# One block for the choice of tokens and the feed-forward products of the routed stage

**Trace summary.** How to read it: one execution, slowest core, us unless ns; L and a number is a source line. 1 busy time by engine, 2 the same in 40 slices (tenths; PEclk the granted TensorE clock), 3 DMA queues, 4 the chain that set the end, 5 groups by cost and what they waited for, 6 DMA issues and landing times. The chain is left out here.

```text
span 1880.8 us, 89026 instructions; the slowest of 8 cores (1867.3 to 1880.8 us)
## 1 busy us (share of the span) xinstructions
PE 1609.2 (86%) x38761; PEld 1041.4 (55%) x38761; DVE 703.5 (37%) x2448; ACT 477.1 (25%) x2090; POOL 485.9 (26%) x941
## 2 busy tenths in 40 slices
PE   4788254838999989999999989999999999999898
PEld 2355123415666666666666666666666666666632
DVE  6445557842333323323233323233332333333243
ACT  3234133002222222222222222222222222222254
POOL 0000104124143232332331413323323324141010
PEclk9589655558999999999999999999999999999899
DMA  1000000120000000000000000000000000000100
GB/s 30 1 1 2 5 1 11 13 36 9 9 8 9 7 9 7 9 8 9 8 10 9 8 9 7 10 8 10 8 10 9 8 9 8 9 8 7 26 1 11
DMA packets 49865, 17.71 MB, mean 9 GB/s; under 512 B 36702, under 2 KB 49070, under 8 KB 49478
## 3 DMA queue, kind: packets, MB, share of 16 engines
q1 hardware_dynamic: 49478, 12.02, 3.5%
HBM read 5.95 MB, written 1.47 MB: 4 GB/s over the span
## 5 line engine op out<-in xcount | busy, mean ns | idle before, releaser
L1936 PE MATMUL rec_bank<-rec_state,rec_h_diag 128*4 128x128 f32 x7968 | 317.0, 273 | 24.6 <-ACT rec_h_diag L1741 5.1
L1981 PE MATMUL rec_bank<-rec_state_turned,rec_y_diag 128*4 128x128 f32 x7936 | 279.1, 273 | 5.2 <-DVE rec_y_diag L1834 3.8
L1902 PE MATMUL rec_bank<-rec_c_own,rec_d_row 128*32 128x32 f32 (+8 forms) x4984 | 228.6, 269 | 17.6 <-DVE rec_d_row L1846 17.2
L1936 PEld LDWEIGHTS rec_bank<-rec_state,rec_h_diag 128*4 128x4 f32 x7968 | 184.1, 86 | 76.8 <-ACT rec_h_diag L1741 63.2
L1617 POOL COPY rec_h_cols<-rec_h_diag 128x16 f32<-128x16 f32 x248 | 52.4, 211 | 643.2 <-PE rec_bank L1946 643.0
L1981 PEld LDWEIGHTS rec_bank<-rec_state_turned,rec_y_diag 128*4 128x4 f32 x7936 | 167.9, 86 | 53.0 <-DVE rec_y_diag L1834 45.2
L1570 POOL TENSOR_TENSOR rec_c_own<-rec_c_raw,rec_sel_row 128x512 f32<-128x512 f32 (+15 forms) x256 | 184.7, 731 | 0.0
L1730 ACT ACTIVATE rec_h_row<-rec_bank 16x128 f32<-16x128 f32 x248 | 66.2, 267 | 461.7 <-PE rec_bank L1953 422.0
L1902 PEld LDWEIGHTS rec_bank<-rec_c_own,rec_d_row 128*32 128x32 f32 x4984 | 103.9, 108 | 80.2 <-DVE rec_d_row L1846 34.8
L1730 ACT ACTIVATE rec_y_row<-rec_bank 8x64 f32<-8x64 f32 x248 | 52.9, 213 | 347.8 <-PE rec_bank L1998 347.8
L1819 DVE SCALAR_TENSOR_TENSOR rec_om<-rec_h_diag,rec_tg 128x16 f32<-128x16 f32 x248 | 45.7, 184 | 226.5 <-ACT rec_tg L1743 213.0
(11 more groups left out here) (379 smaller groups left out, 2621.6 us busy)
## 6 DMA issues: line engine op xcount, KB each, us to landing
rec_d_rows<-rec_d_row SPq DMA_DIRECT2D x992, 2.0 KB
rec_y_rows<-rec_y_row SPq DMA_DIRECT2D x248, 2.0 KB
rec_h_rows<-rec_h_row SPq DMA_DIRECT2D x248, 8.0 KB
tok_xin<-in_x_dram SPq DMA_DIRECT2D x2, 512.0 KB, 5.3
rec_ab_col<-between_ab SPq DMA_DIRECT2D x2, 512.0 KB
rec_c_raw<-between_c_windows SPq DMA_DIRECT2D x64, 8.0 KB
moe_wr<-in_L_ffn_W_dram SPq DMA_DIRECT2D x2, 512.0 KB
tab_p_all<-between_ab SPq DMA_DIRECT2D x1, 512.0 KB, 9.2
```

The lines of the kernel that those rows point to most:

```text
L1902: mm = e.matmul(bank[q][grp(j), 32 * (k + lo):32 * (k + hi)], drow[:, t % 2, 32 * j:32 * j + 32], Cm[q][:, SLOTS[k] + lo:SLOTS[k] + hi, :] ...
L1936: mm = e.matmul(psP[low(g, 4), :], hdiag[:, own:own + 4], SM[now][:, hf, 2 * g + u, :], start=(g > 0 and hf == 0 and u == 0), stop=(hf == ...
L1981: e.matmul(psB[low(2 * hf + v, 4), :], ydiag[:, v, 4 * u:4 * u + 4], SMT[now][:, 2 * u + v, hf, :], start=(u == 0), stop=False)
```

**Old kernel.**

| what | value |
|---|---|
| median of three runs | 1882.91 us (1878.96 to 1885.46) |
| the profiled execution: its own time | 1882.8 us |
| the profiled execution: its span (slowest core) | 1880.8 us |
| spans of the eight cores | 1867.3 to 1880.8 us |
| granted TensorE clock, mean of each core | 0.915 to 0.920 |
| busy: TensorE, VectorE, ScalarE, GpSimd | 86%, 37%, 25%, 26% of the span |

**Reference program.**

```python
weights = (jnp.einsum('bsd,do->bso', x, wr) + br)[..., 0]
k = max(1, int(CAPACITY * s))
kk = k - 1 if k > 1 else 1
_, idx = jax.lax.top_k(weights, k)
sel_idx = idx[:, :kk]
sel = jnp.take_along_axis(x, sel_idx[:, :, None], axis=1)
h = jax.nn.gelu(jnp.einsum('bkd,dh->bkh', sel, w1) + b1)
y = jnp.einsum('bkh,hd->bkd', h, w2) + b2
w_sel = jnp.take_along_axis(weights, sel_idx, axis=1)
y = y * w_sel[..., None]
processed = jnp.zeros_like(x).at[batch_idx, sel_idx].set(y)
return processed + x
```

**Patch.** The wait of GpSimd for the loaded weights and biases moves from before its first square to before its first product with them. The second and third block become one. In its VectorE program one round of the choice stands ahead of each step of the activation, k = 0 to 10; the four rounds that are left and the closing operations follow the last gate. The cubic terms of the even pieces go to GpSimd, in two operations each. The second group's turned input is copied after step 3 on ScalarE and after step 4 on VectorE, where both copied it in step 1. The turned masked weights go to bank 0, and both groups are weighted and added at the end.

```diff
             def _(e):
                 make_identity(e, ident, s_id)
-                e.wait_ge(s_w, 16 * 7)
                 for n in range(G + 4):
                     if n < G:
                         V.wait(e, "cen", n)
@@ -738,6 +737,8 @@
                         e.tensor_tensor(sq[:, n % 2, :, :], rows(XB, n), rows(XB, n), ALU.mult).then_inc(P.sem, 1)
                     m = n - 3
                     if 0 <= m < G:
+                        if m == 0:
+                            e.wait_ge(s_w, 16 * 7)
                         V.wait(e, "xn", m)
                         if m >= 2:
                             V.wait(e, "w", m - 2)
         with nc.Block() as block:
             s_c, s_d, s_t = S.sem("choice"), S.sem("choice_dma"), S.sem("choice_turned")
-
-            @block.tensor
-            def _(e):
-                e.wait_ge(s_c, 1)
-                e.transpose(bank[0][0:2 * B, 0:TL], wt[:, :], ident[0:TL, 0:TL]).then_inc(s_t, 1)
-                e.wait_ge(s_d, 64)
-                e.transpose(bank[1][0:TL, 0:2 * B], swp[:, :], ident[0:2 * B, 0:2 * B]).then_inc(s_t, 1)
+            K = 4 * G
+            assert G == 2
+            a_order, v_order, t_order = [("xT", 0)], [("xT", 0)], [("xT", 0)]
+            for k in range(K + 2):
+                a_order += [("u", k), ("uu", k)] * (k < K) + [("th", k - 2)] * (0 <= k - 2 < K)
+                a_order += [("xT", 1)] * (k == 3)
+            for k in range(K + 3):
+                v_order += [("uw", k - 1)] * (k % 2 == 0 and 0 < k <= K) + [("gg", k - 3)] * (k >= 3) + [("xT", 1)] * (k == 4) + [("yT", 0)] * (k == K)
+            v_order += [("yT", 1)] + [(q, m) for m in range(G) for q in ("yw", "h2")]
+            for n in range(G + 2):
+                t_order += [("h", 4 * n), ("h", 4 * n + 1)] * (n < G) + [("turn", n - 2)] * (0 <= n - 2 < G) + [("h", 4 * n + 2), ("h", 4 * n + 3)] * (n < G)
+                t_order += [("xT", n + 1)] * (n + 1 < G) + [("y", n - 1)] * (0 <= n - 1 < G)
+            A, V, T = Places(S.sem("scalar2"), a_order), Places(S.sem("vector2"), v_order), Places(S.sem("tensor2"), t_order)
+            s_v, s_u = S.sem("set2"), S.sem("u_cubed")
 
...
-            @block.vector
...
-                done(e.tensor_scalar(wt[:, :], wt[:, :], brb[:, 0:1], None, ALU.add))
-                e.wait_ge(s_t, 1)
-                done(e.tensor_copy(wtt[:, :], bank[0][0:2 * B, 0:TL]))
-
-                e.wait_ge(s_d, 32)
-                done(e.tensor_copy(wk[:, :], wv[:, :]))
-                rounds, last = divmod(TOPK - 1, 8)
-                assert rounds == 15
-                for _ in range(rounds):
-                    done(e.max(m8[:, :], wk[:, :]))
-                    done(e.match_replace(wk[:, :], m8[:, :], wk[:, :], -3.0e38))
-                done(e.max(m8[:, :], wk[:, :]))
...
-                done(e.tensor_tensor(pre[:, :], ge[:, :], wv[:, :], ALU.mult))
-                e.wait_ge(s_t, 2)
-                done(e.tensor_copy(sw[:, :], bank[1][0:TL, 0:2 * B]))
-
-
-        with nc.Block() as block:
-
-
...
-            for k in range(K + 12):
-                n, i = k // 4, k % 4
-                a_order += [("u", k), ("uu", k)] * (k < K) + [("th", k - 2)] * (0 <= k - 2 < K)
-                a_order += [("xT", n + 1)] * (i == 1 and n + 1 < G)
-                v_order += [("uw", k - 1)] * (0 <= k - 1 < K) + [("gg", k - 3)] * (0 <= k - 3 < K)
-                v_order += [("yT", n - 2)] * (i == 0 and 0 <= n - 2 < G)
-                v_order += [("xT", n + 1)] * (i == 1 and n + 1 < G) + [("yw", n - 2)] * (i == 2 and 0 <= n - 2 < G) + [("h2", n - 2)] * (i == 3 and 0 <= n - 2 < G)
...
+            @block.gpsimd
+            def _(e):
+                for k in range(0, K, 2):
+                    A.wait(e, "uu", k)
+                    e.tensor_scalar(t2[:, k % 8, :], t2[:, k % 8, :], 1.0 / 0.044715, None, ALU.add).then_inc(s_u, 1)
+                    e.wait_ge(s_u, k + 1)
+                    e.tensor_tensor(t2[:, k % 8, :], t2[:, k % 8, :], u[:, k % 8, :], ALU.mult).then_inc(s_u, 1)
 
             @block.tensor
             def _(e):
+                e.wait_ge(s_c, 1)
+                e.transpose(bank[7][0:2 * B, 0:TL], wt[:, :], ident[0:TL, 0:TL]).then_inc(s_t, 1)
                 e.wait_ge(s_v, 1)
 
...
+                    if n == G:
+                        e.wait_ge(s_d, 64)
+                        e.transpose(bank[0][0:TL, 0:2 * B], swp[:, :], ident[0:2 * B, 0:2 * B]).then_inc(s_t, 1)
...
                     if 0 <= k - 2 < K:
-                        V.wait(e, "uw", k - 2)
+                        if k % 2:
+                            V.wait(e, "uw", k - 2)
+                        else:
+                            e.wait_ge(s_u, k)
                         e.activation(t2[:, (k - 2) % 8, :], t2[:, (k - 2) % 8, :], ACT.Tanh, scale=0.7978845608028654 * 0.044715).then_inc(A.sem, 1)
-                    if i == 1 and n + 1 < G:
-                        start(n + 1)
+                    if k == 3:
+                        start(1)
 
...
+                def choose_round():
+                    done(e.max(m8[:, :], wk[:, :]))
+                    done(e.match_replace(wk[:, :], m8[:, :], wk[:, :], -3.0e38))
+
+                def choose():
+                    done(e.max(m8[:, :], wk[:, :]))
+                    thr = m8[:, last:last + 1]
...
+                    done(e.tensor_tensor(pre[:, :], ge[:, :], wv[:, :], ALU.mult))
+
+                done(e.tensor_scalar(wt[:, :], wt[:, :], brb[:, 0:1], None, ALU.add))
                 e.tensor_scalar(w2s[:, :, :], w2s[:, :, :], 0.5, None, ALU.mult).then_inc(s_v, 1)
 
...
+                e.wait_ge(s_t, 1)
+                done(e.tensor_copy(wtt[:, :], bank[7][0:2 * B, 0:TL]))
                 start(0)
-                for k in range(K + 12):
-                    n, i = k // 4, k % 4
-                    if 0 <= k - 1 < K:
-                        b = (k - 1) % 8
+                e.wait_ge(s_d, 32)
+                done(e.tensor_copy(wk[:, :], wv[:, :]))
+                rounds, last = divmod(TOPK - 1, 8)
+                assert rounds == 15
+                for k in range(K + 3):
+                    if k < rounds:
+                        choose_round()
+                    if k % 2 == 0 and 0 < k <= K:
                         A.wait(e, "uu", k - 1)
-                        e.scalar_tensor_tensor(out=t2[:, b, :], in0=t2[:, b, :], scalar=1.0 / 0.044715, in1=u[:, b, :], op0=ALU.add, op1=ALU.mult).then_inc(V.sem, 1)
-                    if 0 <= k - 3 < K:
+                        e.scalar_tensor_tensor(out=t2[:, k - 1, :], in0=t2[:, k - 1, :], scalar=1.0 / 0.044715, in1=u[:, k - 1, :], op0=ALU.add, op1=ALU.mult).then_inc(V.sem, 1)
+                    if k >= 3:
                         b = (k - 3) % 8
                         A.wait(e, "th", k - 3)
-                        if k - 3 >= 8:
-                            T.wait(e, "y", (k - 3) // 4 - 2)
                         e.scalar_tensor_tensor(out=gg[:, b, :], in0=t2[:, b, :], scalar=1.0, in1=u[:, b, :], op0=ALU.add, op1=ALU.mult).then_inc(V.sem, 1)
-                    if i == 0 and 0 <= n - 2 < G:
-                        T.wait(e, "y", n - 2)
-                        if n >= 3:
-                            T.wait(e, "turn", n - 3)
+                    if k == 4:
+                        start(1)
+                    if k == K:
+                        T.wait(e, "y", 0)
                         e.tensor_scalar(yT[:, :], bank[6][:, 0:2 * L], b2s[:, 0:1], None, ALU.add).then_inc(V.sem, 1)
-                    if i == 1 and n + 1 < G:
-                        start(n + 1)
-                    if i == 2 and 0 <= n - 2 < G:
-                        m = n - 2
-                        T.wait(e, "turn", m)
-                        if m:
-                            V.wait(e, "h2", m - 1)
-                        e.tensor_tensor(yw[:, :, :].rearrange("p (q k) d -> p q k d", q=2),
-                                        bank[7][0:TL, :].rearrange("p (k q d) -> p q k d", k=4, q=2),
-                                        sw[:, 8 * m:8 * m + 8].rearrange("p (q k) -> p q k", q=2).unsqueeze(3).to_broadcast([TL, 2, 4, D]), ALU.mult).then_inc(V.sem, 1)
-                    if i == 3 and 0 <= n - 2 < G:
-                        m = n - 2
-                        V.wait(e, "yw", m)
-                        e.tensor_tensor(rows(HB, m), yw[:, :, :], rows(HB, m), ALU.add).then_inc(V.sem, 1)
+                for _ in range(K + 3, rounds):
+                    choose_round()
+                choose()
+                T.wait(e, "y", 1)
+                T.wait(e, "turn", 0)
+                e.tensor_scalar(yT[:, :], bank[6][:, 0:2 * L], b2s[:, 0:1], None, ALU.add).then_inc(V.sem, 1)
+                e.wait_ge(s_t, 2)
+                done(e.tensor_copy(sw[:, :], bank[0][0:TL, 0:2 * B]))
+                for m in range(G):
+                    T.wait(e, "turn", m)
+                    if m:
+                        V.wait(e, "h2", m - 1)
```

(42 more changed lines are left out.)

**Forecast.** The prediction took VectorE's serial choice of tokens, not TensorE, to bound the stage. Merging (12.4 us) and the moved wait (about 3.2 us) together gave 15.6 us on every core: 1867.5 us, range 1861 to 1874 us.

**Effect.** About level: a run takes 0.42% less time than it did.

The change takes the kernel from 1879.81 us to 1873.66 us (medians of 18 runs each). The ratio is 0.9958, with a 95% interval of 0.9942 to 0.9973, so it is faster by 5 to 11 us. Ratios and mean spans leave out the few executions in which one half of the chip was clearly slower.

The account below looks back on a forecast made before the run.

Parts of the forecast that it names:

- the moved wait: First squares on GpSimd: no longer wait for the weights; of 4.56 us idle, about 3.2 us are on the path.
- the merged stage: Choice and products in one block: the stage ends near 261.4 us, 12.4 us sooner.
- first product begins: Products start beside the rounds: the first can begin near 222 us, 25 us earlier.
- last of the first products ends: Products with the turning between them take about 16.5 us; the last ends near 240 us.
- last gate ends: VectorE after rounds 8 to 10, one cubic term, gates and an output copy: last gate near 247 us.
- four lone rounds, then the close: VectorE behind the last gate: four remaining rounds of 3.8 us, then closing operations of 3.8 us.
- trip of the weights through memory: After the close, the weights go out to memory and back: 3.4 us.
- weighting and sums: End of the stage: both groups' weighting and sums take 3.2 us.
- the second turned input: Its copy waits behind round 4 and two activation steps, an estimated 1 to 2 us.
- GpSimd's operations: Half of the cubic terms go to GpSimd, in two operations of about 1 us, which fits in two pieces.
- nothing behind the stage overlaps it: After the routed stage: its gain of 15.6 us on every core is not overlapped by later work.
- the slower side: Recurrence of about 1,500 us: 1% lower clock takes 15 us and more back, kernel ends at 1884 us; slower, chance 0.01.

Follow-up runs that it names:

- the change on the second chip: The unaltered change timed again against the kernel before, on another chip: ratio 0.9931 (0.9907 to 0.9954), mean span 1858.5 us against 1870.0 us.

**Why the prediction was right in its direction and in the stage, and where it missed.**

**The main cause: the choice and the products run beside each other.** The kernel before chose the tokens on VectorE for 18 us while TensorE, ScalarE and GpSimd stood still, sent the weights through memory, and only then began the products. With both in one block, the stage from its first instruction to the first of the next one takes 56.2 us instead of 71.7 us (mean of eight cores), 15.5 us less, and the same 15.5 or 15.6 us in every trace of the change. With the merge alone, the wait for the weights left where it was, the stage took 58.6 us, so the merge is worth 13.1 us, and the moved wait 2.4 us. The forecast was 12.4 and 3.2 us, 15.6 us together: that the sum is right to 0.1 us is luck, as the two misses cancel. The forecast was made from the rows of one core, on which the stage took 71.1 us, 0.6 us less than the mean of the eight.

**The forecast of the merged stage, step by step.** All distances are from the first round of the choice.

| step | forecast | measured |
|---|---|---|
| first product begins | 0 us | -0.9 us |
| last of the first products ends | 18 us | 17.3 us |
| last gate ends | 25 us | 25.0 us |
| four lone rounds, then the close | 3.8 and 3.8 us | 3.8 and 3.8 us |
| trip of the weights through memory | 3.4 us | 3.3 us |
| weighting and sums | 3.2 us | 3.6 us |
| stage ends earlier than before by | 12.4 us | 12.4 us |

The forecast's terms as it wrote them, 25.1 us to the last gate and then 3.8, 3.8, 3.4 and 3.2 us, add up to 39.3 us, 12.6 us and not 12.4 us less than the 51.9 us before. The measured 39.4 us hide three misses: the first product began 0.9 us early, VectorE needed 7.7 us behind the last product where 7 were forecast, and the weighting took 0.4 us more.

It came this close because VectorE's own order sets the end: its rounds, terms and gates follow each other with one long idle time, 3.14 us for the tanh of the third piece, which stands behind the fifth piece in ScalarE's order. The fifth piece waits for the second turned input, which VectorE copies behind a round, a cubic term and a gate. The copy ended at 245.74 us and the product began at 245.84 us, although its row names no releaser; TensorE idled 2.48 us, 1.7 us more than before, within the 1 to 2 us forecast:

```profile
243.65 0.92 DVE L965 SCALAR_TENSOR_TENSOR ffn_t<-ffn_t,ffn_u 128x496 f32<-128x496 f32 x1
244.49 0.66 DVE L969 SCALAR_TENSOR_TENSOR ffn_gg<-ffn_t,ffn_u 128x496 f32<-128x496 f32 x1
245.08 0.66 DVE L951 COPY ffn_xT<-ffn_bank 64x496 f32<-64x496 f32 x1
```

**The term of the moved wait was too large.** It was put at 3.2 us. The trace has the first squares 3.4 us earlier, but they no longer run back to back: the second one waits for VectorE, and GpSimd's first product with the weights took 1.81 us instead of 1.26 us beside a VectorE operation. 2.4 us are left. With only the wait moved, the stage was just 1.6 us shorter, since on six of its eight cores the second output product then ran mostly at half clock and took 3.2 to 3.5 us instead of 1.88 us; before, two of eight were slow (3.0 and 3.6 us).

**GpSimd's operations were mis-sized, and what they cost VectorE was put at nothing.** They were forecast at about 1 us each and took 1.45 and 1.23 us. That size had no effect: even the longest pair, 3.2 us, fit in two pieces. But the four cubic terms that stayed on VectorE began while GpSimd's second operation ran and took 1.62, 0.92, 1.25 and 0.77 us instead of 0.67 us, 1.9 us more in all, on every core. Behind each pair VectorE's operations follow without idle time, behind the first pair up to the copy that the fifth piece waits for, behind the second pair to the end of the close, so nearly all of the 1.9 us should be in the stage's length. This is an estimate from the rows; no run left the cubic terms on VectorE. The four terms given away saved VectorE 4 x 0.67 = 2.7 us, so by it giving them away was worth about 0.8 us.

**The step that missed: "nothing behind the stage overlaps it", so 15.6 us come off the time.** The result was 7.9 us by the ratio (0.9958, 0.9942 to 0.9973), and 1873.66 us is within the range only at its upper edge. In two later comparisons on two chips the same kernel gave 13.0 us (0.9931) and 13.7 us (0.9927). The gain of the stage is whole in every trace; what hides it lies outside the stage. In the trace of the first comparison the stretch ahead of the stage, whose work is the same, was 3.9 us longer, the recurrence 5.3 us and the tail 2.3 us. TensorE's granted clock was 1.00 or 0.50 in most stretches of all traces, but in some 0.81. Cores 2 and 3 ran at 0.81 for 78 and 75 us of the recurrence and took 1348.0 and 1346.4 us for it, the other six 1338.1 to 1344.8 us. Cores 0 and 1 ran at 0.81 for 83 and 93 us ahead of the stage and took 219.1 and 211.3 us for that part, the other six 201.5 to 209.0 us. The trace before had no stretch at 0.81. Two windows on core 2, then the second of them on core 4:

```profile
417.00:490.00 73.00, 70.72 (x1743) 47.10 (x1731) 21.85 (x96) 16.86 (x94) 25.38 (x49) 0.81 0.03 7
405.00:525.00 120.00, 113.34 (x2964) 75.14 (x2964) 33.73 (x154) 26.07 (x149) 42.80 (x81) 0.84 0.04 8
```

```profile
405.00:525.00 120.00, 114.33 (x3289) 77.09 (x3293) 37.07 (x169) 28.83 (x167) 44.65 (x82) 0.99 0.04 9
```

After the length stand the busy time and count of TensorE's matmuls, and the granted clock is the third number from the end. At a mean clock of 0.84 TensorE got through 2964 matmuls and was just as busy; at 0.99 it was 3289. Of the 5.3 us, 3.8 us were busy time and 1.4 us idle. TensorE was busy in the recurrence for 1250 to 1253 us in the seven traces without a stretch at 0.81 in it, merged or not, and for 1255 and 1256 us in the two with one. It idled in it for 86 and 88 us in the first two traces, before and after, and for 78 to 81 us in the seven later ones.

**Is anything given back?** Three runs speak against it. With the rounds left out of the separate stage, 14.0 us less in the stage were 14.5 us less in the mean span of the cores (standard error 2.3 us). With the merged stage made as long again as before by sixteen spare rounds, the ratio was 1.0000 (0.9972 to 1.0029), where a loss of 6 to 8 us would have given 1.003 to 1.004. With both kernels traced on one chip, all that lies behind the stage was 2.2 us longer, and the mean span over all runs 14 to 17 us shorter. Less clear are two others: the change on the second chip had a mean span shorter by 11.5 us for 15.5 us in the stage, the merge alone by 8.1 us for 13.1 us, with standard errors of 1.3 and 1.9 us. The kernel before against itself came out at 0.9984, 3 us apart. So a loss of the size that the first comparison suggests, 7 us, is refuted as a rule; whether 0 to 4 us are given back stays open, as does why the first comparison came out lowest. Its interval does not reach the 0.9918 that the stage alone would give. No trace puts such a loss in one place.

The forecast gave the slower side as a clock that falls in the recurrence after the earlier start. It put the recurrence at about 1,500 us; it took 1338 us, so 1% of it is 13 us. A start 14 us earlier did not bring a lower clock on in the unmerged kernel. With the merged block the case is open. A clock of 0.81, for 75 to 157 us in all, was granted to two neighbouring cores each time, in the recurrence (two pairs) or ahead of the stage (three pairs), all in three of the five traces of kernels with the merged block and none in the four traces without it. That can be chance, and those ahead of the stage come before the merged block has run in that execution.

The timed runs give a finer measure, the time lost to the clock: one minus a core's mean clock, times its span. In the mean it was 156.2 us before (71 runs) and 151.5 us with the change (32 runs). The shorter stage alone takes 6.1 us off by the traces, so 1.4 us more were lost elsewhere (standard error 0.9 us). By the same working it is 2.9 us (1.5) with the merge alone and 2.8 us (2.0) with the merged stage padded to its old length, but 0.6 us (1.5) with the wait alone and -0.5 us (0.9) with the rounds left out. This is a hint, not proof, that merged kernels lose a little more. It is not time one for one: two cores that ran at 0.81 for 157 us lost 29 us by this measure, and their recurrence was 16 us longer than that of the other six. At that price 1.4 to 2.9 us of lost clock are an estimated 1 to 2 us of time, within the 0 to 4 us left open above.

**What to carry to other kernels.**

A serial chain of small operations on one engine, with the others idle, is worth laying among the next stage's work even if that work uses the same engine: add up the engine's own program in its new order, and the sum gives the stage's end (here within 0.1 us, from single steps that missed by up to 0.9 us and cancelled). Add what a second engine costs the first when both work on the same kind of operand at once: 1.9 us here, which the forecast left out. Where the slowest of eight cores is the metric and it lies 7 to 10 us above their mean, a gain of 15 us in one stage is read from the stage in the traces and from the mean span of the cores; one comparison of medians can show half of it. When clocks of two kernels are compared, take off first what the changed stage itself contributes. Take the trace of before and after from one chip before a stage further on is blamed for the rest.

**What the runs showed of the hardware.**

Each cubic term of VectorE, a `scalar_tensor_tensor` with two inputs in SBUF, that began while GpSimd's `tensor_tensor` ran waited for its end. GpSimd's and VectorE's rows of core 0 with the change (start, length):

```profile
239.50 1.23 POOL L829 TENSOR_TENSOR ffn_t<-ffn_t,ffn_u 128x496 f32<-128x496 f32 x1
...
249.18 1.45 POOL L827 TENSOR_SCALAR ffn_t<-ffn_t 128x496 f32<-128x496 f32 x1 [5.15 <-ACT ffn_t L908]
250.71 1.23 POOL L829 TENSOR_TENSOR ffn_t<-ffn_t,ffn_u 128x496 f32<-128x496 f32 x1
252.49 1.88 POOL L827 TENSOR_SCALAR ffn_t<-ffn_t 128x496 f32<-128x496 f32 x1 [0.54 <-ACT ffn_t L908]
```

```profile
239.65 1.62 DVE L965 SCALAR_TENSOR_TENSOR ffn_t<-ffn_t,ffn_u 128x496 f32<-128x496 f32 x1 [1.37 <-ACT ffn_t L908]
...
251.23 1.25 DVE L965 SCALAR_TENSOR_TENSOR ffn_t<-ffn_t,ffn_u 128x496 f32<-128x496 f32 x1
252.40 0.66 DVE L969 SCALAR_TENSOR_TENSOR ffn_gg<-ffn_t,ffn_u 128x496 f32<-128x496 f32 x1
```

Alone, the cubic term takes 0.67 us. Here it took 1.62 and 1.25 us and ended each time 0.5 us after GpSimd's product (240.73 and 251.94 us): 1.9 us in all four terms, on every core of the five traces with the merged block. The rounds were not held up: `match_replace` took 0.39 us beside GpSimd's `tensor_tensor` as without it. The gate at 249.70 us, which has two such inputs too, ran in 0.67 us while GpSimd's `tensor_scalar` was under way. The other way about, the `tensor_scalar` that began at 252.49 us, 0.09 us after a gate, took 1.88 us instead of 1.45 us. The Trainium skill, SBUF — State Buffer, section "SBUF: two separate sides", calls the port pair that the two engines share an exclusive lock, held for the whole instruction by whichever begins first, a GpSimd operation or one of VectorE with two SBUF inputs. With `tensor_tensor` on GpSimd this trace agrees (1.62 us instead of 0.67 us); with `tensor_scalar` on GpSimd and the gate behind it, the gate's 0.67 us show no wait.

The recurrence's length, 1328.7 to 1342.9 us in the mean of the cores over nine traces with the same code for it, was not expected to scatter by 1%. TensorE's granted clock has three levels in these traces, 0.50, 0.81 and 1.00; the one at 0.81 came on two neighbouring cores at a time while the other cores of the same half of the chip stayed at the other two.
